# The edge stage of a GNN and mixture-of-experts kernel: superblocks of 6, 7 and 7 blocks for four of 5, prior sums added in PSUM

**Profiler page.** One profiled execution on the slowest core, in us unless ns is written; L12 is line 12 of the kernel. 1 busy time (PEld: TensorE's weight loads), 2 busy tenths in 40 slices (PEclk: granted clock), 3 DMA queues, 4 the chain that ended last, 5 costly groups with the idle time before them and its releaser, 6 DMA issues.

```text
span 942.5 us, 12343 instructions
## 1 busy us (share of the span) xinstructions
PE 868.8 (92%) x3936; PEld 706.6 (75%) x3936; DVE 763.0 (81%) x1695; ACT 419.4 (45%) x716; POOL 382.2 (41%) x665
## 2 busy tenths in 40 slices
PE   5366469989999999999999999999999999999998
PEld 4256357867888888888888888888788888888776
DVE  6767978769788897988979889798897988877663
ACT  3273334544445444454444544445444454443431
POOL 8889686354342343423334244242442424110000
PEclk9587869999999999999999999999999999999999
DMA  6865432127344353443525435254362533321302
GB/s 164 177 155 138 142 81 49 44 68 164 93 113 130 73 150 83 122 121 80 150 66 143 121 74 155 59 150 112 80 154 66 147 97 93 104 64 53 89 13 75
DMA packets 74904, 99.22 MB, mean 105 GB/s; under 512 B 44083, under 2 KB 44083, under 8 KB 69840
## 3 DMA queue, kind: packets, MB, share of 16 engines
q1 hardware_dynamic: 49080, 89.01, 37.0%
q0 software_dynamic: 25760, 9.42, 5.0%
HBM read 55.06 MB, written 25.60 MB: 86 GB/s over the span
## 4 chain that ended last, share of the span: by engine, by line
PE 81%; DVE 7%; POOL 5%; issue 4%; DMA 1%; SPq 1%; ACT 0%; POOLq 0%; DVEq 0%
PE ps L1512 27%; PE ps L1550 22%; PE ps L1474 22%; PE ps L1543 4%; POOL x_tile L449 2%; PE ps L1569 2%; PE ps L1402 1%; SPq L345 1%; PE ps L1480 1%; PE ps L1558 1%; DVE z_tile L1058 1%; DVE blocks L1070 1%; PE ps L1448 1%; DVE same L880 1%; DVE st L1049 1%
## 5 line engine op out<-in xcount | busy, mean ns | idle before, releaser
L510 POOL TENSOR_TENSOR sc<-st 125x4 f32<-125x4 f32 x40 | 8.4, 211 | 343.4 <-DVE st L1049 188.4
L1550 PE MATMUL ps<-w_lo,h_hi 128*125 128x512 f32 x320 | 126.3, 395 | 0.0
L1550 PE MATMUL ps<-w_hi,h_hi 128*125 128x512 f32 x320 | 126.0, 394 | 0.0
L1550 PE MATMUL ps<-w_hi,h_lo 128*125 128x512 f32 x320 | 126.0, 394 | 0.0
L1512 PE MATMUL ps<-xT_hi,w_hi 128*128 128x500 f32 x380 | 108.2, 398 | 4.9 <-issue 3.1
L1117 DVE TENSOR_TENSOR x_tile<-ps,x_tile 125x512 f32<-125x512 f32 x80 | 54.3, 682 | 70.9 <-PE ps L1550 69.1
L536 POOL DMA_INDIRECT u_tile<-edge_sums,table_row x76 | 98.9, 1302 | 29.7 <-issue 21.2
L680 ACT ACTIVATE xn_tile<-x_tile,sc 125x512 f32<-125x512 f32 x80 | 58.7, 806 | 107.3 <-POOL sc L563 95.8
L1512 PE MATMUL ps<-xT_hi,w_lo 128*128 128x500 f32 x380 | 102.9, 393 | 0.0
L717 ACT ACTIVATE h_hi<-hid 128x500 fp32r<-128x500 f32 x80 | 48.5, 626 | 121.9 <-DVE hid L1122 121.9
L1512 PE MATMUL ps<-xT_lo,w_hi 128*128 128x500 f32 x380 | 101.3, 388 | 0.0
(11 more groups left out here) (215 smaller groups left out, 1779.1 us busy)
## 6 DMA issues: line engine op xcount, KB each, us to landing
xn_tile<-blocks SPq DMA_DIRECT2D x304, 64.0 KB, 2.0
x_tile<-in_x SPq DMA_DIRECT2D x20, 896.0 KB
z_tile<-blocks SPq DMA_DIRECT2D x272, 64.0 KB
out<-x_tile SPq DMA_DIRECT2D x19, 896.0 KB
edge_sums<-sums SPq DMA_DIRECT2D x4, 672.0 KB
x_tile<-in_x SPq DMA_DIRECT2D x20, 104.0 KB
out<-x_tile SPq DMA_DIRECT2D x19, 104.0 KB
edge_sums<-sums SPq DMA_DIRECT2D x4, 448.0 KB
```

What stands on the lines that cost most here:

```text
L1550: op = t.matmul(ps[0:P, ffn2_bank(g, j), :], lhs[:, m, j * P:(j + 1) * P], rhs[:, m, :], start=False, stop=m == MC - 1 and n == 2)
```

**Old kernel.**

| | before |
|---|---|
| median of 3 runs | 943.27 us |
| profiled execution, its time | 944.22 us |
| profiled execution, its span | 942.5 us |
| PE busy | 868.8 us (92%) |
| DVE busy | 763.0 us (81%) |
| ACT busy | 419.4 us (45%) |
| POOL busy | 382.2 us (41%) |
| PE share of the chain that ended last | 81% |
| granted TensorE clock, mean | 0.96 |

**Reference program.**

```python
x = x + gnn(layernorm(x), [src, dst], W, b)            # x: (10000, 512), 2500 edges, dst sorted
x = x + ffn(layernorm(x), ...)                          # 16 experts, top 4, 2 shared, width 32

def gnn(x, edge_index, W, b):
    n = x.shape[0]
    loops = jnp.arange(n)
    row = jnp.concatenate([edge_index[0], loops])
    col = jnp.concatenate([edge_index[1], loops])
    deg = segment_sum(ones, row, num_segments=n)
    dis = rsqrt(deg)
    norm = dis[row] * dis[col]
    h = x @ W.T + b
    out = segment_sum(norm[:, None] * h[row], col, num_segments=n)
    return relu(out)

def ffn(x, gate_w, re_w1, re_b1, re_w2, re_b2, se_w1, se_b1, se_w2, se_b2):
    gate_probs = softmax(x @ gate_w.T)
    top_v, top_i = top_k(gate_probs, 4)
    combine = one-hot(top_i) weighted by softmax(top_v)
    routed = sum over e of combine[:, e:e+1] * (gelu(x @ re_w1[e] + re_b1[e]) @ re_w2[e] + re_b2[e])
    shared = mean over the two shared experts of the same form
    return routed + shared
```

**Patch.** The 20 blocks form three superblocks of 6, 7 and 7. The scalars of the row normalisation are made in five batches (6, 3, 4, 4 and 3 blocks), with the arithmetic about the power on VectorE and the power alone on GpSimd. Blocks of the first superblock are normalised twice, by ScalarE straight into the high part and by VectorE into a free tile, from which the low part is taken. Prior sums of the second and third superblock are multiplied by the identity (plain f32) into the same PSUM bank as the sums, and ScalarE copies every sum out. The loads of `wn` and `w1`, their conversions and the products for S stand at other places in the programs. `dis` over all nodes is made by ScalarE's square root, VectorE's reciprocal and one refinement step, in place of four powers on GpSimd.

```diff
-    K = 5
-    NS = NB // K
-    SB = K * P
+    SUPER = ((0, 6), (6, 13), (13, 20))
+    NS = len(SUPER)
+    BATCH = ((0, 6), (6, 9), (9, 13), (13, 17), (17, 20))
+    KA, KB = 7, 7
...
+        AT_BANK = [3, 4, 5, 6, 7, 3, 6, 7, 3, 6]
+        LOOK = 4
+        def sum_bank(s, i):
+            return i % (5 if s == NS - 1 else 4)
+        def sums_before(s, i):
+            order = [(s2, i2) for s2 in range(NS) for i2 in range(SUPER[s2][1] - SUPER[s2][0])]
+            same_bank = [n + 1 for n, (s2, i2) in enumerate(order) if (s2, i2) < (s, i) and sum_bank(s2, i2) == sum_bank(s, i)]
+            return same_bank[-1] if same_bank else 0
+        def prior_cols(i):
+            return (6, i * T) if i < 5 else (7, (i - 5) * T)
...
-            sp.dma_start(wn[:, :, :], gnn_w.rearrange("(c p) i -> p c i", p=128)).then_inc(w_in, 16)
             sp.dma_start(gate_n[:, :], gate_w).then_inc(w_in, 16)
             sp.dma_start(gb[:, :], gnn_b.rearrange("(c p) -> p c", p=128), allow_slow_non_contiguous=True).then_inc(w_in, 16)
             sp.wait_ge(b1_clear, 1)
             sp.dma_start(b1[SH0:128, MC:MC + 1], se_b1.rearrange("j (f a) -> (j f) a", a=1), allow_slow_non_contiguous=True).then_inc(w_in, 16)
+            sp.wait_ge(xe_in[0], 16 * (BATCH[0][1] - BATCH[0][0]))
...
+                start = SUPER[s][0]
+                for b_start, b_end in SUM_CHUNKS[s]:
+                    sp.wait_ge(sum_ready, start + b_end)
+                    rows_v = table[(start + b_start) * P:(start + b_end) * P, :].rearrange("(i q) d -> q i d", q=P)
                     for rows in (slice(0, HALF), slice(HALF, P)):
-                        sp.dma_start(rows_v[rows, :, :], sums[rows, s % 2, b_start:b_end, :]).then_inc(table_in, 16)
+                        sp.dma_start(rows_v[rows, :, :], sums[s][rows, b_start:b_end, :]).then_inc(table_in, 16)
...
+                write_sums(0)
+                sp.wait_ge(e_summed, SUPER[0][1])
+                load(0)
+                write_sums(1)
+                sp.wait_ge(e_summed, SUPER[1][1])
+                load(1)
+                load(2)
...
-                for s in range(NS - 1):
-                    write_sums(s)
-                    sp.wait_ge(e_summed, K * (s + 1))
-                    load(s)
+                write_sums(2)
...
...
+                                      bounds_check=N - 1, oob_is_err=False).then_inc(xe_in[batch_of(b)], 16)
+            def gather_prior(s, i0, i1):
+                start, end = SUPER[s]
+                if s == 1:
+                    pool.wait_ge(b_cleared, 1)
+                else:
+                    pool.wait_ge(a_cleared, 1)
+                pool.wait_ge(prior_rows, 5 * s)
+                pool.wait_ge(table_in, TABLE_IN[s])
+                for i in range(i0, i1):
+                    gp.indirect_dma_start(sums[s][0:P, i, :], None, table[0:start * P, :],
+                                          bass.IndirectOffsetOnAxis(prior_row[0:P, start + i:start + i + 1], 0),
+                                          bounds_check=start * P - 1, oob_is_err=False).then_inc(prior_in[i], 16)
+            def edge_rstd(n):
+                start, end = BATCH[n]
+                pool.wait_ge(e_var, n + 1)
+                gp.tensor_tensor(e_sc[0:P, 1, start:end], e_sc[0:P, 0, start:end], neg_half[0:P, start:end], ALU.pow).then_inc(e_root, 1)
 
             pool.wait_ge(node_ready, 3)
-            for b in range(3 * K):
+            for b in range(13):
                 gather_edges(b)
-            edge_scalars(0)
-            for b in range(3 * K, NB):
+            edge_rstd(0)
+            for b in range(13, NB):
                 gather_edges(b)
-            edge_scalars(1)
-            clear_prior(1)
+            edge_rstd(1)
+            gather_prior(1, 0, 3)
+            edge_rstd(2)
+            gather_prior(1, 3, 7)
+            gp.memset(sums_a[0:P, :, :], 0.0).then_inc(a_cleared, 1)
+            edge_rstd(3)
+            edge_rstd(4)
+            pool.wait_ge(deg_src_ready, 2 * len(BATCH))
             gp.tensor_tensor(dis_src[0:P, :], deg_src[0:P, :], neg_half[0:P, :], ALU.pow).then_inc(dis_src_ready, 1)
...
+            gather_prior(2, 0, 7)
...
+            def scaled_high(b):
+                act.wait_ge(e_scalars, 1)
+                sc.activation(high_home(b), edge_rows(b), ACT.Identity,
+                              bias=e_sc[0:P, 2, b:b + 1], scale=e_sc[0:P, 1, b:b + 1]).then_inc(e_split_hi, 1)
+            def normalise(b):
+                act.wait_ge(e_scalars, batch_of(b) + 1)
+                sc.activation(edge_rows(b), edge_rows(b), ACT.Identity,
+                              bias=e_sc[0:P, 2, b:b + 1], scale=e_sc[0:P, 1, b:b + 1]).then_inc(e_normed, 1)
+            def high(b):
+                act.wait_ge(e_normed, b - BATCH[0][1] + 1)
+                if b >= SUPER[2][0]:
+                    act.wait_ge(e_summed, SUPER[0][1])
+                sc.activation(high_home(b), edge_rows(b), ACT.Copy).then_inc(e_split_hi, 1)
+            def sum_out(s, i):
+                act.wait_ge(e_summed, SUPER[s][0] + i + 1)
+                sc.activation(sums[s][0:P, i, :], ps[0:P, sum_bank(s, i), :], ACT.Copy).then_inc(sum_ready, 1)
...
+            for b in range(*SUPER[0]):
+                scaled_high(b)
+            for i in range(6):
+                sum_out(0, i)
             act.wait_ge(w_in, 80)
             for c in range(KC):
                 op = sc.activation(wn[:, c, :], wn[:, c, :], ACT.Copy, accum_out=w_sum[:, c:c + 1])
             op.then_inc(wsum_ready, 1)
+            for b in range(6, 9):
+                normalise(b)
+                high(b)
+            normalise(9)
+            high(9)
+            for i in range(3):
+                normalise(10 + i)
+                high(10 + i)
+                sum_out(1, i)
+            for i in range(3, 7):
+                sum_out(1, i)
             act.wait_ge(wsum_ready, 3)
             for c in range(KC):
                 sc.activation(wn[:, c, :], wn[:, c, :], ACT.Identity, bias=beta[:, c:c + 1]).then_inc(w_biased, 1)
-            normalise(3)
-            high(3)
+            for b in range(13, 17):
+                normalise(b)
+                high(b)
+            for b in range(17, 20):
+                normalise(b)
+                high(b)
+            for i in range(5):
+                sum_out(2, i)
...
+            def edge_var(n):
+                start, end = BATCH[n]
+                dve.wait_ge(e_mv_ready, end)
+                dve.wait_ge(deg_src_ready, 2 * (n + 1))
+                v.scalar_tensor_tensor(out=e_sc[0:P, 0, start:end], in0=e_mv[0:P, start:end, 1], scalar=EPS,
+                                       in1=deg_src[0:P, start:end], op0=ALU.add, op1=ALU.mult).then_inc(e_var, 1)
+            def edge_bias(n):
+                start, end = BATCH[n]
+                dve.wait_ge(e_root, n + 1)
+                v.scalar_tensor_tensor(out=e_sc[0:P, 2, start:end], in0=e_mv[0:P, start:end, 0], scalar=-1.0,
+                                       in1=e_sc[0:P, 1, start:end], op0=ALU.mult, op1=ALU.mult).then_inc(e_scalars, 1)
+            def first_normed(b):
+                dve.wait_ge(e_scalars, 1)
+                v.tensor_scalar(sums_a[0:P, b, :], edge_rows(b), e_sc[0:P, 1, b:b + 1], e_sc[0:P, 2, b:b + 1],
+                                ALU.mult, ALU.add).then_inc(e_normed0, 1)
+            def first_low(b):
+                dve.wait_ge(e_split_hi, b + 1)
+                dve.wait_ge(e_normed0, b + 1)
+                v.tensor_tensor(low_edge_rows(b), sums_a[0:P, b, :], f32(e_hi_a[0:P, b, :]), ALU.subtract).then_inc(e_split_lo, 1)
...
...
+            edge_var(0)
             edge_newest(0)
+            edge_bias(0)
+            first_normed(0)
+            for b in range(1, 6):
+                first_normed(b)
+                first_low(b - 1)
+            first_low(5)
+            deg_pick(1)
             edge_stats(1)
-            edge_lo(0)
-            edge_same(1)
-            edge_last(1)
+            edge_var(1)
             prior_pick(1)
+            edge_bias(1)
+            deg_pick(2)
             edge_stats(2)
...
+            edge_var(2)
             dve.wait_ge(wsum_ready, 1)
             v.tensor_tensor(w_sum[:, :], gb[:, :], w_sum[:, :], ALU.subtract).then_inc(wsum_ready, 1)
             dve.wait_ge(wsum_ready, 2)
             v.tensor_scalar(beta[:, :], w_sum[:, :], 1.0 / D, None, ALU.mult).then_inc(wsum_ready, 1)
+            edge_bias(2)
+            dve.wait_ge(at_turned, 10)
+            dve.wait_ge(a_dst_ready, 1)
+            dve.wait_ge(consts, 18)
+            edge_same(1)
+            edge_last(1)
+            for b in range(6, 10):
+                edge_lo(b)
+            edge_newest(1)
+            deg_pick(3)
+            for b in range(10, 13):
+                edge_lo(b)
+            edge_stats(3)
+            edge_var(3)
+            deg_pick(4)
+            edge_bias(3)
+            dve.wait_ge(e_summed, SUPER[1][1])
```

(228 more changed lines are left out.)

265 lines of the change are left out of this document (108 added, 157 removed).

**Forecast.** The time at which the finished edge table can be fetched was taken to set the end. Terms -18 + 10 + 13 + 4.5 + 4 gave +13.5 us, taken as +11 for waits that hide some: 954 us, range 941 to 965.

**Outcome.** Run time went up by 2.9%.

| | before | changed |
|---|---|---|
| median, 4 runs each | 943.12 us | 970.83 us (969.27 to 972.58) |
| ratio, 95% interval | | 1.0293 (1.0272 to 1.0314) |
| span of the profiled execution | 942.5 us | 968.2 us |
| TensorE's sums of the first superblock done | 51.5 us (5 blocks) | 46.6 us (6 blocks) |
| TensorE's sums of all superblocks but the last done | 89.2 us (15 blocks) | 89.9 us (13 blocks) |

The forecast was slower, but with 954 us; the measured time lies above its range. The spans differ by 25.7 us. By the trace 17.9 us of that are lost up to the first fetch, 6.9 us between the fetch and the first FFN product, and 0.9 us behind it. Up to the fetch it goes in three parts: the first superblock ends 4.8 us earlier, the way from there to the last superblock takes 43.3 us where two laps took 37.8, and the last superblock takes 43.8 us to the fetch where it took 26.6.

What follows compares the result with a forecast made beforehand.

Steps and rivals of the forecast that it cites:

- The credit for the missing lap, -18 us: Edge stage: one lap of four removed, about 15 us, and two gathers fewer before the first scalars, about 3 us.
- eats part of what the missing lap saves: Last superblock: VectorE waits for all of superblock two before statistics and masks, so TensorE idles; no separate size given.
- The prior sums as plain f32 products, +13 us: TensorE in the edge stage: 14 products of 512 columns, 0.9 us each, nearly all before an awaited sum.
- Extra pairs +10 us: TensorE's sums: products over pairs of blocks rise from 120 to 154, priced at 9.10 us for 30.
- S +4.5 us: S products on TensorE: formerly in a gap VectorE left, now between the last superblock's sums, 4.5 us.
- A power behind prior gathers on GpSimd, +4 us: Third batch's scalars queue behind three prior gathers on GpSimd; VectorE waits some 4 us, its masks behind it.
- The moved weight conversions, counted as nothing: Stage behind the table: it keeps its work, and the moved weight conversions cost nothing.
- The other side: Edge stage: prior products and extra pairs fill TensorE's idle time, 12 us return, 937 us; chance of faster 0.17.

Runs made afterwards that it cites:

- both orders: Changed kernel with waits, splits and powers reordered and the weight conversions back where they stood before, no work left out: 952.9 us, ratio 1.0072.

**Why the prediction was wrong.**

**What the change did.** It made four superblocks of the edge stage into three and put the sums' inputs, the addition of earlier sums and the weight work at other places. The kernel became 2.9% slower: 970.8 us against 943.1, ratio 1.0293 (1.0272 to 1.0314).

**The main cause** is that the change added work to TensorE in a chain that the missing lap did not shorten. Between the end of the first superblock's sums and the first fetch from the finished table TensorE was busy 58.1 us where it had been busy 39.0, and idle 29.0 us where it had been idle 25.4, although there was a superblock less. For the work: cutting the products that add the earlier sums from 512 to 8 columns took 9.8 us off the kernel's time, and cutting 77 pairs of blocks to 62 and the S products to a tenth another 7.4.

The idle time stayed because of the order of the engines' own programs. TensorE waited 25.5 us for VectorE's last-row tile, in two waits, where two such waits were 12.4 us before; reordering three programs, with no work changed, took 14.3 us off: a power of 1.05 us on GpSimd that stood behind a table write and three gathers, splits on ScalarE that stood behind copies of sums, and a wait of VectorE for the whole second superblock that the masks behind it didn't need. The two are not separate shares: in the profiled executions either alone brought the fetch from 133.7 us back to about its old 115.9 (117.3 with less work, 115.3 with the new order). Another 6.9 us were lost between the fetch and the first FFN product.

**The credit for the missing lap, -18 us: wrong, and the step that failed.** The forecast credited a whole lap of 15 us and 3 us for an earlier start. The first superblock did end 4.8 us earlier, at 46.6 us. But all superblocks except the last were done at 89.9 us, against 89.2 before, and with two blocks fewer. With the added TensorE work cut and both orders put right together, the kernel with three superblocks took 945.3 us where the one with four takes 944.0 (ratio 1.0012, 1.0001 to 1.0024), and its fetch came 3.6 us earlier in its fastest execution: as this kernel is built, the missing lap gave almost none of the 18 us. What set the end there were the prior gathers (7.9 us to landing) and the table write, with the DMA engines busy at a share of 1.03, in part by the load of w1 that had been moved there. The forecast had seen that VectorE waits for all of superblock two and said that this "eats part of what the missing lap saves"; TensorE stood 10.1 us there, and no term of the sum had it. The 15 us were high by their own rows, too: lookup, pick, masks, last rows and addition are 6.8 us, and a gather in the chain of the kernel before landed after 4.6, 11.4 together. A lap is not a fixed cost that goes with its number: masks for 7 blocks took 4.65 us where those for 5 took 2.66, and a lap's waits grow with what is put between them.

**The prior sums as plain f32 products, +13 us: right.** Five took 4.49 us, 0.90 each, as the forecast had scaled them from products of 80 columns; all 14 are some 12.3 us, an estimate from the 12 in the chain (10.55 us). Cutting them to 8 columns took about 9.5 us of that away and returned 9.8. The Trainium skill, FP8 and Floating Point Precision, section TensorE Precision Notes, says that true FP32 takes four passes through the array. The trace agrees: a plain f32 product of 512 columns took 0.86 to 0.90 us where an fp32r product of the same width took 0.23 (12 in 2.76 us).

**Extra pairs +10 us and S +4.5 us: too large.** Leaving out 15 of the 17 extra pairs and nine tenths of the S products returned 7.4 us together. S did stand in the open, 4.33 us in the chain. The pairs were priced at 0.30 us a product, a mean over a row whose first products start 0.43 us apart and the later ones 0.23; at 0.23 it is 7.8 us for the 34. That some of the pairs also lay in time that TensorE had is inferred and not shown.

**A power behind prior gathers on GpSimd, +4 us: right in kind, too small.** VectorE stood 6.9 us for it, and with the power ahead of the gathers, as part of the new order, TensorE took up the second superblock 6.3 us earlier.

**The moved weight conversions, counted as nothing: wrong.** From the first fetch to the first FFN product it was 43.4 us before and 50.4 after. With the conversions put back alone the kernel took 966.8 us, 4.1 less. Two copies of 2.3 us on ScalarE and two subtractions of 2.8 us on VectorE now all stood behind the first z tile. Before, three of the four ran ahead of it: those of w1 started before the fetch, and the copy of w2 ran while the first rows were landing. This stretch is as much on the path as the edge stage.

**The other side**, that the added products fall in idle time and a lap is saved whole, at 937 us, did not come: no run, not even the stripped ones, had a median below 945.

**What stays open.** How the 14.3 us of the reordering divide over its three moves is not known. The load of w1 stayed in every run where the change had put it: that it helps to fill the DMA engines in the last lap is read from the trace, and what it costs is not isolated. What the missing lap would give without it is not known either.

**What to carry to other kernels.**

Where engines hand work round in laps, count what each engine waits for in every lap before crediting a lap less, and the work that the change adds between the laps: the waits are set by what stands ahead in each engine's own program, and larger laps bring larger waits. Put each instruction in an engine's program behind the latest thing it needs, not behind the latest thing that a neighbour needs; here a power of 1 us, a few splits and one memset in the wrong places cost 14 us together. Work moved out of one stage has to be priced in the stage it goes to, against that stage's own path and its DMA traffic.

**What the runs showed that was not expected.**

The costs didn't add up: 17.2, 14.3 and 4.1 us alone, 25.5 together: less TensorE work and the new order each bring the fetch back by 16.5 to 18.4 us, and behind that the prior gathers and the last table write set it. And TensorE's granted clock over nearly the same stretch of the last lap was 1.00 in one order of the programs and 0.81 in the other, although in both TensorE was busy throughout from 74 to 90 us and paused 1.68 us ahead of S, so that the same 20 products of S took 4.56 or 7.17 us. The kernels with reordered waits spread over 6 to 9 us from run to run, the others over 1 to 4 us, and the ten runs with both orders fell on two levels, 946.7 to 947.3 us and 952.9 to 955.5; whether the clock is the reason wasn't settled.
